# Fetching a context tensor in two halves, and moving the ends of two pipelined blocks, in a one-core gated cross-attention kernel

## The chip, the cores and the metric

The kernel runs on one core of a Trainium2 chip. The metric is the device time of one execution in microseconds (us): before the change 208.58 us, the median of three runs (208.14 to 209.37). The profile shown here is of one further execution, which took 209.84 us; its trace spans 208.0 us from the first instruction to the last. Work is measured on TensorE (PE), VectorE (DVE), ScalarE (ACT), GpSimd (POOL) and on the DMA queue of SyncE (SP).

## The reference, cut to what matters

Eight rows `x` (128 x 256 each) pass through four gated residual stages:

```python
x = x + tanh(g_xattn[0]) * conv_attention(ctx, ctx, layernorm(x), ssm_kernel, D)   # 16 heads of 8
x = x + tanh(g_ffn[0])   * lora_ffn(layernorm(x), ...)       # top-8 router over 64 ranks
x = x + tanh(g_xattn[1]) * int8_cross_attention(layernorm(x), ctx, ...)  # 16 heads of 16, softmax
x = x + tanh(g_ffn[1])   * moe(layernorm(x), ...)            # 8 experts, top 2, and a shared one
```

In the first stage each of 16 heads forms the products `k_i * k_j` of its 8 context channels at each of 256 positions, convolves them causally along the positions with the head's kernel (with `D` on the diagonal), and contracts the outcome with the normalised row. In the third stage rows are quantised to 8 bits, projected, scored against 128 keys, and the scores go through a softmax.

## The kernel before, in words

There is no scheduler. Each engine has its instructions written out in program order, and semaphores carry every dependency; an engine that waits holds back all that stands behind the wait on that engine. "Block" below means one of the eight batch rows (128 tokens x 256).

**Start and head stage.** SP issues the inputs on one queue: the first half of the rows (X, blocks 0 to 3), the whole context (CT, 1024 KB, partition = position within a half, then the two halves of 128 positions, then blocks and channels), the second half of the rows, the Toeplitz form of the kernel of heads 0 and 1 (`lags(0, kern)`), and WKV; then it waits for a small round trip through DRAM (`lagged`) and issues the other heads' Toeplitz forms and the remaining weights. ACT's own queue brings the kernel, constants (CON) and a broadcast row of parameters (ROW). DVE normalises (`stats`, L882 and L885; `shifts`, L891), makes the products of heads 0, 4, 8, 12 (`upper` L341 and `lower` L348, called by `head_products`), adds D to the Toeplitz forms of heads 0 and 1 (`toeplitz`, L852), and scales the transposed queries (`q_out`, L858). POOL makes the products of the other heads with the same two helpers. PE transposes normalised rows (L1314, blocks 0 to 3 ahead of head 0 and 4 to 7 behind it) and runs `convolve(h)` for the 16 heads: three products, L1334 to L1336, of which L1334 and L1335 read only the first half of the positions, and L1336 the second.

**Second stage and first scores.** One loop per engine over steps s = 0 to 10 runs the LoRA stage as a pipeline. Block s enters, block s - 2 is routed (`f_route`, eight small DVE steps, L975 to L992), block s - 3 gets its result added (`f_out`, L997, which sets semaphore x2). The third stage starts inside its last steps: normalising and quantising of blocks 0 to 2 (`a_quant`, L1017 to L1028), and the scores of block 0 (`first_scores`, L1485, in two halves) with their row maxima (`a_max(0, 0)` and `a_max(0, 1)`, L1037) and subtractions (`a_subtract`, L1047).

**Third stage.** A loop over s = 0 to 7 on each engine. PE transposes and projects block s + 2 (`a_transpose` L1459, `a_project` L1465, `a_q_transpose` L1472), scores block s + 1 (`a_scores`, L1498, into the same four PSUM banks for every block, so it waits until DVE and ACT have subtracted the maxima of block s), and turns block s - 1 for the softmax (`a_turn`, L1512). ACT evacuates each of these (`a_zt_` L642, `a_q0_` L648, `a_q_` L654, `a_zq_` L638, `a_exp` L669) and does the last quarter of each block's subtraction (`a_last_subtract`, L664). The wait in `a_scores(b)` is

```python
pe.wait_ge(a_q, 2 * (b + 1)); pe.wait_ge(kbd, 2 * (b + 1))
pe.wait_ge(a_sub, 2 * b);     pe.wait_ge(a_sa, 4 * b)
```

The fourth stage, experts over XBAR-transposed rows, is not touched.

Of the kernel before, what the change touches and what calls it, by code (L numbers as in the profile page):

```python
# [27 lines left out]
P = 128  # L28
# [45 lines left out]
def build(nc, x, ctxr, kern, consts, rows, cols, wff, bt, wkv, wqp, gate, w1, w3, w2, sw1, sw3, sw2, out):  # L74
    with ExitStack() as ctx:
# [3 lines left out]
        def sem(name):  # L79
            return ctx.enter_context(nc.semaphore(name))  # L80
# [133 lines left out]
        L = {n: sem("ld_" + n) for n in ("x0", "x1", "kern", "lag", "g", "ctx", "k0", "k1", "k2", "k3", "con", "row", "col", "wff", "bt", "wkv",  # L214
# [119 lines left out]
        def dve_has(h):  # L334

            return h % 4 == 0

        def upper(eng, h):

            k = CTH[:, :, HD0 * h:HD0 * h + HD0]  # L340
            return eng.tensor_tensor(KV[:, h % RING, :, 0:32].rearrange("p c (i j) -> p c i j", i=4),  # L341
                                     k[:, :, 0:4].unsqueeze(3).to_broadcast([P, AB, 4, 8]),
                                     k.unsqueeze(2).to_broadcast([P, AB, 4, 8]), ALU.mult)

        def lower(eng, h):

            k = CTH[:, :, HD0 * h + 4:HD0 * h + 8]
            return eng.tensor_tensor(KV[:, h % RING, :, 32:48].rearrange("p c (i j) -> p c i j", i=4),  # L348
                                     k.unsqueeze(3).to_broadcast([P, AB, 4, 4]),
                                     k.unsqueeze(2).to_broadcast([P, AB, 4, 4]), ALU.mult)  # L350
# [39 lines left out]
        def _(sp):  # L390
            def lags(n, src):

                lo, hi = TC[n], TC[n + 1]
                sp.dma_start(T[:, lo:hi, :], bass.AP(src.tensor, lo * 384, [[1, P], [384, hi - lo], [1, 2 * P]])
                             ).then_inc(L["k%d" % n], 16)

# [5 lines left out]
            sp.dma_start(CT[:, :, :, :], ctxr).then_inc(L["ctx"], 16)  # L402
            rows_in(1)
            lags(0, kern)
            sp.dma_start(WKV[:, :, :], wkv).then_inc(L["wkv"], 16)
# [3 lines left out]
            lags(3, lagged)  # L409
            sp.dma_start(WFF[:, :, :], wff).then_inc(L["wff"], 16)  # L410
# [27 lines left out]
        def _(pool):  # L438
# [7 lines left out]
            for h in range(NH0):  # L446
                if not dve_has(h):
                    if h >= RING:
                        pool.wait_ge(conv, h - RING + 1)
                    if h == 3:  # L450
                        pool.wait_ge(nmr, 2)
                    upper(nc.gpsimd, h).then_inc(kv_p, 1)
                    lower(nc.gpsimd, h).then_inc(kv_p, 1)
# [101 lines left out]
        def _(act):  # L555
# [187 lines left out]
            for s in range(NB):  # L743
                if s + 2 < NB:
                    a_zt_(s + 2)
# [10 lines left out]
                a_last_subtract(s)  # L756
# [80 lines left out]
        def _(dve):  # L837
# [59 lines left out]
            head_products(0)  # L897
# [4 lines left out]
            shifts(1)  # L902
            toeplitz(1)
# [217 lines left out]
            for s in range(NB + 3):  # L1121
# [16 lines left out]
                if end:  # L1138
                    f_out(s - 3)
# [15 lines left out]
                if s == NB:  # L1155
                    a_max(0, 0)
# [10 lines left out]
            for s in range(NB):  # L1167
# [5 lines left out]
                a_subtract(s, 1)  # L1173
                if new and s >= 1:
                    a_stats(s + 3, 0)
# [127 lines left out]
        def _(pe):  # L1303
# [13 lines left out]
            def convolve(h):  # L1317
# [5 lines left out]
                if dve_has(h):  # L1323
                    pe.wait_ge(kv_d, 2 * (h // 4 + 1))
                else:
                    pe.wait_ge(kv_p, 2 * (h - h // 4))
# [8 lines left out]
                M(two, T[:, h, P:2 * P], kv[:, 0:NB], start=True, stop=False)  # L1335
                M(two, T[:, h, 0:P], kv[:, NB:2 * NB], start=False, stop=True).then_inc(conv, 1)  # L1336
# [283 lines left out]
            for s in range(NB):  # L1620
# [6 lines left out]
                if s + 2 < NB:  # L1627
                    a_project(s + 2)
                if s >= 1:
                    a_turn(s - 1, 1)  # L1630
# [5 lines left out]
                if s + 1 < NB:  # L1636
                    a_scores(s + 1)
# [144 lines left out]
```

## Time and profile before

| what | value |
|---|---|
| median of three runs | 208.58 us |
| the profiled execution | 209.84 us, span 208.0 us |
| PE busy, 0 to 48 us / 48 to 97 / 97 to 116 / 116 to 160 / 160 to 208 | 37.1 / 44.4 / 14.2 / 36.7 / 41.0 us |
| DVE busy in the same stretches | 38.2 / 36.9 / 14.2 / 41.8 / 33.3 us |
| ACT busy in the same stretches | 13.9 / 19.9 / 8.9 / 37.8 / 26.2 us |
| granted TensorE clock in them | 1.00 / 1.00 / 0.73 / 1.00 / 0.98 |
| PE, DVE, ACT, POOL busy over the span | 83, 79, 51, 41% |

The stretches are the head stage, the LoRA stage, the passage into the attention stage, the attention stage, and the experts. The granted clock is a share of 2.4 GHz. A line number is that of the kernel before; one line is one kind of instruction, as named above.

### The profile page before, as it was taken

The numbers are of one execution on the slowest core, as the hardware profiler recorded it, in microseconds if no ns is written. First come the engines' busy times: TensorE is split into PE (matmuls) and PEld (weight loads), VectorE is DVE, ScalarE is ACT, GpSimd is POOL, SyncE is SP. The second block draws the span as 40 slices with busy tenths as digits, with TensorE's granted clock in tenths as the row PEclk, the third lists the DMA queues.
The fourth block names the chain that finished last, engine by engine and source line by source line (L and its number), as shares of the span: only waits on it lengthen the run. The fifth ranks groups of instructions, "written<-read, shape, count | busy, mean of one in ns | idle before, by whom it ended". The sixth has DMA issues, their size and how long they took to land.

```text
span 208.0 us, 3594 instructions
## 1 busy us (share of the span) xinstructions
PE 173.4 (83%) x1156; PEld 110.6 (53%) x1156; DVE 164.3 (79%) x465; ACT 106.7 (51%) x280; POOL 85.3 (41%) x123
## 2 busy tenths in 40 slices
PE   0369999998998998978677968888789988998992
PEld 0226555557574555644245646655657735753660
DVE  0788989995347899997948999999994898577754
ACT  2450153201233243564158869889979885535540
POOL 1385566208295552167303220513222278409400
PEclk9999999999999999999658999999999999999998
DMA  5979962000000000000000000000000036936993
GB/s 170 393 225 367 392 241 80 0 3 0 0 0 2 0 3 2 0 0 0 2 3 0 0 5 0 3 2 3 0 3 0 3 74 130 129 76 113 187 206 101
DMA packets 22625, 15.17 MB, mean 73 GB/s; under 512 B 17648, under 2 KB 21328, under 8 KB 22096
## 3 DMA queue, kind: packets, MB, share of 16 engines
q1 hardware_dynamic: 21968, 13.94, 25.3%
q10 hardware_dynamic: 640, 1.02, 1.3%
q8 instruction: 9, 0.15, 0.3%
q14 instruction: 8, 0.07, 0.1%
HBM read 9.68 MB, written 1.07 MB: 52 GB/s over the span
## 4 chain that ended last, share of the span: by engine, by line
PE 42%; DVE 28%; issue 14%; DMA 6%; ACT 5%; POOL 4%; SPq 0%; DVEq 0%; POOLq 0%
PE PS L1334 5%; PE PS L1336 5%; PE PS L1335 5%; DMA X<-x 4%; PE PS L1422 4%; PE PS L1670 3%; DVE SM L1037 3%; PE PS L1398 3%; PE PS L1356 3%; DVE R L1047 3%; POOL R L507 2%; PE PS L1688 2%; PE PS L1365 2%; DVE T_R L975 2%; DMA R<-R 2%
## 5 line engine op out<-in xcount | busy, mean ns | idle before, releaser
L1037 DVE TENSOR_REDUCE SM<-PS 128x8 f32<-128x1024 f32 x16 | 18.8, 1212 | 3.7 <-PE PS L1498 2.5
L1512 PE MATMUL PS<-CON,R 128*128 128x128 f32 x128 | 19.0, 281 | 1.2 <-ACT R L669 1.2
L476 POOL TENSOR_TENSOR R<-R,CON 128x256 f32<-128x256 f32 x16 | 9.6, 618 | 25.3 <-PE PS L1498 16.2
L507 POOL TENSOR_SCALAR R<-QT,SM 128x256 bf16<-128x256 f32 x32 | 15.8, 511 | 9.9 <-DVE SM L1118 9.6
L341 POOL TENSOR_TENSOR R<-CT 128x512 f32<-128x512 f32 x12 | 13.4, 1113 | 13.6 <-PE PS L1336 7.8
L1277 DVE TENSOR_TENSOR R<-R,PS 128x512 bf16<-128x512 f32 (+1 forms) x17 | 11.6, 682 | 9.0 <-PE PS L1670 4.3
L669 ACT ACTIVATE R<-PS 128x512 f32<-128x512 f32 x32 | 18.4, 602 | 0.4 <-PE PS L1512 0.3
L1670 PE MATMUL PS<-R 128*128 128x512 bf16 x64 | 16.4, 379 | 1.2 <-DMA R<-R 1.2
L1512 PEld LDWEIGHTS PS<-CON,R 128*128 128x128 f32 x128 | 14.5, 143 | 3.7 <-issue 3.2
L567 ACT ACTIVATE LNV<-MV,EPSC 128x1 f32<-128x1 f32 (+1 forms) x22 | 6.5, 295 | 17.7 <-DVE MV L960 11.2
L1334 PE MATMUL PS<-R,T_R 128*128 128x384 f32 x32 | 13.8, 514 | 2.0 <-DVE T_R L852 2.0
L793 ACT ACTIVATE R<-PS 128x512 f32<-128x512 f32 x17 | 10.1, 593 | 10.5 <-PE PS L1670 10.3
L486 POOL TENSOR_TENSOR T_R<-T_R,SWPB 128x256 f32<-128x256 f32 x5 | 3.6, 727 | 28.0 <-ACT T_R L688 28.0
L1047 DVE TENSOR_TENSOR R<-PS,SM 128x1024 f32<-128x1024 f32 (+1 forms) x16 | 14.6, 945 | 0.0
L1688 PE MATMUL PS<-R 128*128 128x256 bf16 (+1 forms) x80 | 13.6, 296 | 0.9 <-DVE R L1277 0.7
L515 POOL TENSOR_TENSOR R<-R 128x1024 f32<-128x1024 f32 x6 | 14.1, 2351 | 0.0
L1335 PE MATMUL PS<-R,T_R 128*128 128x384 f32 x32 | 13.6, 509 | 0.0
L1336 PE MATMUL PS<-R,T_R 128*128 128x384 f32 x32 | 13.6, 509 | 0.0
L1422 PE MATMUL PS<-WFF,T_R 128*128 128x352 f32 x32 | 11.4, 480 | 2.5 <-ACT T_R L618 2.1
L1688 PEld LDWEIGHTS PS<-R 128*128 128x128 bf16 (+1 forms) x80 | 9.0, 116 | 6.6 <-DVE R L1277 3.1
L462 POOL TENSOR_TENSOR R<-R,ROW 128x256 f32<-128x256 f32 x8 | 6.1, 768 | 15.1 <-ACT R L609 15.0
L588 ACT CAST R<-WST 128x2048 bf16<-128x2048 f32 x3 | 5.7, 1898 | 12.8 <-DMA WST<-w 12.8
(155 smaller groups left out, 431.1 us busy)
## 6 DMA issues: line engine op xcount, KB each, us to landing
WST<-w SPq DMA_DIRECT2D x3, 1024.0 KB, 11.2
T_R<-lagged SPq DMA_DIRECT2D x2, 768.0 KB, 7.6
X<-x SPq DMA_DIRECT2D x2, 512.0 KB, 6.8
CT<-ctxr SPq DMA_DIRECT2D x1, 1024.0 KB, 7.4
y<-X SPq DMA_DIRECT2D x8, 128.0 KB, 1.8
WKV<-wkv SPq DMA_DIRECT2D x1, 512.0 KB, 9.7
WQP<-wqp ACTq DMA_DIRECT2D x1, 512.0 KB, 6.2
R<-sw SPq DMA_DIRECT2D x3, 128.0 KB, 4.4
```

The lines of the kernel that those rows point to most:

```text
L507: nc.gpsimd.tensor_scalar(XB[:, u % XS, j, :], MX[:, b, :], GG[:, b, e:e + 1], 1.0, ALU.mult, ALU.mult).then_inc(e_xb, 1)
L515: nc.gpsimd.tensor_tensor(pair[:, :, 0:512], pair[:, :, 0:512], pair[:, :, 512:1024], ALU.add).then_inc(fold, 1)
L669: nc.scalar.activation(ET[:, b % 2, 4 * k:4 * k + 4, :], PS[:, 4 + k % 2, :].rearrange("p (h n) -> p h n", h=4), ACT.Exp).then_inc(a_ex, 1)
L1037: V_.tensor_reduce(MX1[:, b % 2, 8 * c:8 * c + 8], S4[:, 8 * c:8 * c + 8, :], AX.X, ALU.max, negate=True).then_inc(a_mx, 1)
L1047: V_.tensor_tensor(SS[:, a, ks, :], S4[:, ks, :], MX1[:, a, ks].unsqueeze(2).to_broadcast([P, n, P]), ALU.add).then_inc(a_sub, 1)
L1334: M(one, T[:, h, 0:P], kv[:, 0:NB], start=True, stop=True)
L1335: M(two, T[:, h, P:2 * P], kv[:, 0:NB], start=True, stop=False)
L1336: M(two, T[:, h, 0:P], kv[:, NB:2 * NB], start=False, stop=True).then_inc(conv, 1)
L1422: ins = M(PS[:, 6 + b % 2, 0:352], FZT[:, b % 2, k, :], WFF[:, k, :], start=(k == 0), stop=(k == NL - 1))
L1512: ins = TR(PS[:, 4 + k % 2, P * h:P * h + P], SS[:, b % 2, 4 * k + h, :], I)
L1670: ins = M(PS[:, 2 + 2 * (v % 2) + n, :], lhs, rhs, start=(k == 0), stop=(k == NL - 1))
L1688: ins = M(acc(g, j), src[:, P * j:P * j + P], W2[:, e - 1, :] if e >= 1 else SW2, start=(e == 0 and j % 2 == 0), stop=(e == NE), skip_grou ...
```

## The change

Six edits, none of which alters what is computed.

1. CT is fetched as two transfers of 512 KB, one for each half of the positions. The first stays where CT was; the second takes WKV's place behind the Toeplitz form of heads 0 and 1, with a semaphore of its own (ctx1). WKV is issued after the other Toeplitz forms.
2. DVE makes the products of head 0 in two pieces: the first half ahead of the statistics of the second rows, the second half after `shifts(1)` and ahead of `toeplitz(1)`. POOL makes those of head 1 in two pieces. PE waits for the second piece of head 0 only ahead of L1336.
3. `a_max(0, 0)` moves from step 8 of DVE's loop to step 9, and `f_out(6)` (block 6) from the middle of step 9's routing to its end, just ahead of that maximum.
4. `f_out(7)` moves from between the two first subtractions to behind `a_subtract(0, 1)`.
5. ACT's `a_last_subtract(0)` moves ahead of `a_zt_(2)`.
6. PE's `a_scores(1)` moves from behind `a_q_transpose(2)` to ahead of it.

```diff
             rows_in(0)
-            sp.dma_start(CT[:, :, :, :], ctxr).then_inc(L["ctx"], 16)
+            sp.dma_start(CT[:, 0, :, :], ctxr[:, 0, :, :]).then_inc(L["ctx"], 16)
             rows_in(1)
             lags(0, kern)
-            sp.dma_start(WKV[:, :, :], wkv).then_inc(L["wkv"], 16)
+            sp.dma_start(CT[:, 1, :, :], ctxr[:, 1, :, :]).then_inc(L["ctx1"], 16)
             sp.wait_ge(L["lag"], 16)
             lags(1, lagged)
             lags(2, lagged)
             lags(3, lagged)
+            sp.dma_start(WKV[:, :, :], wkv).then_inc(L["wkv"], 16)
...
             pool.wait_ge(L["ctx"], 16)
-            for h in range(NH0):
+            upper(nc.gpsimd, 1, 0, NB).then_inc(kv_p, 1)
+            lower(nc.gpsimd, 1, 0, NB).then_inc(kv_p, 1)
+            pool.wait_ge(L["ctx1"], 16)
+            upper(nc.gpsimd, 1, NB, AB).then_inc(kv_p, 1)
+            lower(nc.gpsimd, 1, NB, AB).then_inc(kv_p, 1)
+            for h in range(2, NH0):
...
             dve.wait_ge(L["ctx"], 16)
-            head_products(0)
+            upper(V_, 0, 0, NB).then_inc(kv_d, 1)
+            lower(V_, 0, 0, NB).then_inc(kv_d, 1)
             stats(1)
...
             toeplitz(0)
             shifts(1)
+            dve.wait_ge(L["ctx1"], 16)
+            upper(V_, 0, NB, AB).then_inc(kv_d, 1)
+            lower(V_, 0, NB, AB).then_inc(kv_d, 1)
             toeplitz(1)
...
-                if end:
+                if end and s <= NB:
                     f_out(s - 3)
...
-                if s == NB:
+                if s == NB + 1:
+                    f_out(s - 3)
                     a_max(0, 0)
...
                 a_subtract(s, 1)
+                if s == 0:
+                    f_out(NB - 1)
...
             for s in range(NB):
+                if s == 0:
+                    a_last_subtract(0)
                 if s + 2 < NB:
                     a_zt_(s + 2)
...
                     a_project(s + 2)
+                if s == 0:
+                    a_scores(1)
```

SP's queue at the start of the program. Before (CT is the context, T_R the Toeplitz forms):

```order
L399 DMA X<-x 128x1024
L402 DMA CT<-ctxr 128x2048
L399 DMA X<-x 128x1024
L394 DMA T_R<-kern 128x2x256
L405 DMA WKV<-wkv 128x1024
L394 DMA T_R<-lagged 128x2x256
L394 DMA T_R<-lagged 128x6x256 x2
```

And of the change:

```order
L399 DMA X<-x 128x1024
L402 DMA CT<-ctxr 128x1024
L399 DMA X<-x 128x1024
L394 DMA T_R<-kern 128x2x256
L405 DMA CT<-ctxr 128x1024
L394 DMA T_R<-lagged 128x2x256
L394 DMA T_R<-lagged 128x6x256 x2
L410 DMA WKV<-wkv 128x1024
```

Half of the context moved from second to fifth place, and WKV from fifth to eighth.

DVE where the LoRA stage passes into attention, before: from the first maximum of block 0 (L1037), through the routing of block 7 (L975 to L992) with block 6's addition (L997) inside it, to the second maximum and the first subtraction (L1047):

```order
L1037 TENSOR_REDUCE SM<-PS 128x8
L975 TENSOR_SCALAR T_R<-T_R 128x32
L977 RECIPROCAL T_R<-T_R 128x32
L979 TENSOR_TENSOR T_R<-T_R,ROW 128x64
L997 SCALAR_TENSOR_TENSOR X<-PS,TG,X 128x256
L983 MAX T_R<-T_R 128x8
L985 MATCH_REPLACE T_R<-T_R 128x64
L987 SCALAR_TENSOR_TENSOR T_R<-T_R 128x64
L990 RECIPROCAL T_R<-T_R 128x1
L992 SCALAR_TENSOR_TENSOR T_R<-PS,T_R 128x64
L1037 TENSOR_REDUCE SM<-PS 128x8
L1047 TENSOR_TENSOR R<-PS,SM 128x1024
```

And of the change, where the same instructions carry line numbers larger by 13 (L1010 is the addition, L1050 the maximum, L1060 the subtraction), from the routing of block 7 to the two subtractions:

```order
L988 TENSOR_SCALAR T_R<-T_R 128x32
L990 RECIPROCAL T_R<-T_R 128x32
L992 TENSOR_TENSOR T_R<-T_R,ROW 128x64
L996 MAX T_R<-T_R 128x8
L998 MATCH_REPLACE T_R<-T_R 128x64
L1000 SCALAR_TENSOR_TENSOR T_R<-T_R 128x64
L1003 RECIPROCAL T_R<-T_R 128x1
L1005 SCALAR_TENSOR_TENSOR T_R<-PS,T_R 128x64
L1010 SCALAR_TENSOR_TENSOR X<-PS,TG,X 128x256
L1050 TENSOR_REDUCE SM<-PS 128x8 x2
L1060 TENSOR_TENSOR R<-PS,SM 128x1024
L1060 TENSOR_TENSOR R<-PS,SM 128x512
```

The routing now comes first and unbroken; the addition and both maxima follow it; the addition of block 7, which stood between the two subtractions, now stands behind them.

PE at the same place, before: the last product of the LoRA stage (L1432, block 7), then the projection of block 2 (L1459, L1465, L1472), the scores of block 1 (L1498) and the first turn of block 0 (L1512):

```order
L1432 MATMUL PS<-BT,T_R 128x256
L1459 MATMUL PS<-IDB,R 128x128 x2
L1465 MATMUL PS<-R 128x256 x2
L1472 MATMUL PS<-CON,T_R 128x128 x2
L1498 MATMUL PS<-R 128x256 x8
L1512 MATMUL PS<-CON,R 128x128 x4
```

And of the change (line numbers larger by 20):

```order
L1452 MATMUL PS<-BT,T_R 128x256
L1479 MATMUL PS<-IDB,R 128x128 x2
L1485 MATMUL PS<-R 128x256 x2
L1518 MATMUL PS<-R 128x256 x8
L1492 MATMUL PS<-CON,T_R 128x128 x2
L1532 MATMUL PS<-CON,R 128x128 x4
```

The scores of block 1 and the last transposition of block 2's query changed places.

## Rows read from the trace of the kernel before

**Rows 1.** The chain that ended last, head stage: start us, us, what

```profile
1.66 9.08 DMA X<-x
...
12.87 1.65 PE PS L1334 x2
...
18.70 0.65 PE PS L1334 x2
```

**Rows 2.** DMA issues: line, KB each, us from issue to landing

```profile
ROW<-rows ACTq DMA_DIRECT2D x1, 302.0 KB, 9.3
```

**Rows 3.** Timeline of the start: start us, us, instruction, idle before and releaser

```profile
1.65 0.46 ACTq L558 DMA_DIRECT2D ROW<-rows  x1
...
5.33 1.40 DVE L882 BATCH_NORM_STATS2 ST<-X 128x6 f32<-128x256 f32 x4 [5.33 <-DMA X<-x]
...
8.62 0.69 DVE L341 TENSOR_TENSOR R<-CT 128x512 f32<-128x512 f32 x1 [0.65 <-DMA CT<-ctxr]
...
9.23 1.26 DVE L348 TENSOR_TENSOR R<-CT 128x256 f32<-128x256 f32 x1
...
12.49 0.32 DVE L852 SCALAR_TENSOR_TENSOR T_R<-CON,ROW,T_R 128x128 f32<-128x128 f32 x1
...
15.13 1.66 DVE L858 TENSOR_SCALAR QT<-PS,TG 128x256 f32<-128x256 f32 x4
```

**Rows 4.** Stretches: length, busy PE, PEld, DVE, ACT, POOL, granted clock, DMA, GB/s

```profile
100.00:100.50 0.50, 0.33 (x4) 0.00 (x0) 0.50 (x2) 0.00 (x0) 0.01 (x1) 0.90 0.00 0
...
110.50:110.75 0.25, 0.09 (x1) 0.10 (x2) 0.25 (x1) 0.25 (x2) 0.25 (x1) 0.72 0.00 0
```

**Rows 5.** Timeline of the passage into attention, DVE

```profile
98.03 1.22 DVE L1037 TENSOR_REDUCE SM<-PS 128x8 f32<-128x1024 f32 x1 [1.18 <-PE PS L1485]
...
99.17 0.17 DVE L975 TENSOR_SCALAR T_R<-T_R 128x32 f32<-128x32 f32 x1
...
99.91 0.48 DVE L997 SCALAR_TENSOR_TENSOR X<-PS,TG,X 128x256 f32<-128x256 f32 x1
...
101.62 1.21 DVE L1037 TENSOR_REDUCE SM<-PS 128x8 f32<-128x1024 f32 x1
...
104.87 0.40 DVE L1017 TENSOR_SCALAR R<-X,MV,RS 128x256 f32<-128x256 f32 x1
...
108.99 2.35 DVE L1037 TENSOR_REDUCE SM<-PS 128x8 f32<-128x1024 f32 x2 [2.49 <-PE PS L1498]
...
114.37 0.41 DVE L1017 TENSOR_SCALAR R<-X,MV,RS 128x256 f32<-128x256 f32 x1 [0.75 <-ACT RS L570]
```

**Rows 6.** The same timeline, ACT

```profile
96.96 0.20 ACT L624 ACTIVATE T_R<-PS 128x32 f32<-128x32 f32 x1 [1.03 <-PE PS L1422]
...
105.57 1.13 ACT L664 ACTIVATE R<-PS,SM 128x128 f32<-128x128 f32 x4
...
106.56 0.83 ACT L654 ACTIVATE R<-PS,COL,WS 128x128 f32<-128x128 f32 x2
...
107.25 0.46 ACT L638 ACTIVATE R<-R 128x256 bf16<-128x256 f32 x1
...
110.23 0.37 ACT L642 COPY R<-PS 128x256 bf16<-128x256 bf16 x1 [2.53 <-PE PS L1459]
```

**Rows 7.** The same timeline, PE

```profile
98.57 0.70 PE L1432 MATMUL PS<-BT,T_R 64*128 64x256 f32 x2 [0.36 <-ACT T_R L629]
...
104.55 0.61 PE L1465 MATMUL PS<-R 128*128 128x256 bf16 x2 [0.46 <-ACT R L642]
...
105.72 0.69 PE L1472 MATMUL PS<-CON,T_R 128*128 128x128 f32 x2 [0.56 <-ACT T_R L648]
...
106.84 2.09 PE L1498 MATMUL PS<-R 32*128 32x256 f32 x16 [0.43 <-ACT R L664]
...
108.87 1.11 PE L1512 MATMUL PS<-CON,R 128*128 128x128 f32 x4
...
109.77 0.42 PE L1459 MATMUL PS<-IDB,R 128*128 128x128 bf16 x2
```

More of the change, by code:

```diff
@@ L211, in build @@
         GG = take(NB * NE).rearrange("p (b n) -> p b n", b=NB)
-        L = {n: sem("ld_" + n) for n in ("x0", "x1", "kern", "lag", "g", "ctx", "k0", "k1", "k2", "k3", "con", "row", "col", "wff", "bt", "wkv",
+        L = {n: sem("ld_" + n) for n in ("x0", "x1", "kern", "lag", "g", "ctx", "ctx1", "k0", "k1", "k2", "k3", "con", "row", "col", "wff", "bt", "wkv",
                                          "wqp", "gate", "w1", "w3", "w2", "sw1", "sw3", "sw2")}
@@ L336, in dve_has, with upper, lower @@
             return h % 4 == 0
[L338 to L350, printed above, removed]
+        def upper(eng, h, lo=0, hi=AB):
+            k = CTH[:, lo:hi, HD0 * h:HD0 * h + HD0]
+            return eng.tensor_tensor(KV[:, h % RING, lo:hi, 0:32].rearrange("p c (i j) -> p c i j", i=4),
+                                     k[:, :, 0:4].unsqueeze(3).to_broadcast([P, hi - lo, 4, 8]),
+                                     k.unsqueeze(2).to_broadcast([P, hi - lo, 4, 8]), ALU.mult)
+        def lower(eng, h, lo=0, hi=AB):
+            k = CTH[:, lo:hi, HD0 * h + 4:HD0 * h + 8]
+            return eng.tensor_tensor(KV[:, h % RING, lo:hi, 32:48].rearrange("p c (i j) -> p c i j", i=4),
+                                     k.unsqueeze(3).to_broadcast([P, hi - lo, 4, 4]),
+                                     k.unsqueeze(2).to_broadcast([P, hi - lo, 4, 4]), ALU.mult)
         def f_bank(b):
@@ L755, in _ @@
                     a_exp(s - 1, 1)
-                a_last_subtract(s)
+                if s >= 1:
+                    a_last_subtract(s)
                 if s + 2 < NB:
@@ L1322, in convolve @@
                     pe.wait_ge(L["k%d" % TC.index(h)], 16)
-                if dve_has(h):
-                    pe.wait_ge(kv_d, 2 * (h // 4 + 1))
+                if h == 0:
+                    pe.wait_ge(kv_d, 2)
+                elif dve_has(h):
+                    pe.wait_ge(kv_d, 2 * (h // 4 + 1) + 2)
                 else:
-                    pe.wait_ge(kv_p, 2 * (h - h // 4))
+                    pe.wait_ge(kv_p, 2 * (h - h // 4) + 2)
                 if h == 2:
@@ L1335, in convolve @@
                 M(two, T[:, h, P:2 * P], kv[:, 0:NB], start=True, stop=False)
+                if h == 0:
+                    pe.wait_ge(kv_d, 4)
                 M(two, T[:, h, 0:P], kv[:, NB:2 * NB], start=False, stop=True).then_inc(conv, 1)
@@ L1635, in _ @@
                     a_turn(s - 1, 3)
-                if s + 1 < NB:
+                if s >= 1 and s + 1 < NB:
                     a_scores(s + 1)
```

## The prediction

> **What bounds the kernel now.** I read the chain that ended last first, then the timelines of the two places that the edits touch. The chain begins with the rows' second half, which lands at 10.74 us (1.66 + 9.08); DVE normalises it, adds D to head 0's Toeplitz form, and PE starts head 0 at 12.87 [rows 1]. From there PE has no gap in the head stage: head 0 and four transposed blocks to 18.70, then a pair of products every 0.65 us [rows 1]. So the whole head stage, and all behind it, hangs on the start at 12.87. The first pair of head 0 took 1.65 us against 0.65 for head 1: by these durations PE ran at 1.2 GHz first and at 2.4 GHz before 18.70.
>
> The second place is the passage into attention. DVE sits idle for 1.18 us before the first maximum at 98.03, and only then routes block 7, from 99.17 to 101.62 [rows 5]; yet the exponential that this routing waits for was there at 97.16 (96.96 + 0.20) [rows 6]. What follows is serial: second maximum, subtractions, last quarter of the subtraction on ACT at 105.57 [rows 6], scores of block 1 at 106.84 to 108.93 [rows 7], maxima of block 1 at 108.99 [rows 5]. ACT then waits 2.53 us, until 110.23, for the transposition of block 3, and DVE waits once more at 114.37 for an ACT result [rows 5, 6]: from 110.23 on ACT is what the next block hangs on. The granted clock falls at about 100.4 and rises at about 110.6 [rows 4], so the products in between ran at 1.2 GHz.
>
> **The start.** X, half 1, is third in the queue before and after, but with 512 KB less ahead of it. X's first half landed at 5.33 and CT at 8.62 [rows 3], 3.29 us for 1024 KB; X's second half, 512 KB, came 2.12 us after CT. If half of CT takes half of its 3.29, X lands 1.65 earlier; if a 512 KB transfer takes the 2.12 that X took, it lands 1.17 earlier (3.29 - 2.12), at 9.57. The Toeplitz addition of head 0 started 1.75 after X's landing (12.49 - 10.74), so it moves to between 10.84 and 11.32. It also waits for ROW, which landed at 10.95 (1.65 + 9.3) [rows 2, 3] and is not moved: 10.95 to 11.32, a gain of 1.17 to 1.54. I take the middle, **1.35**.
>
> The Trainium skill (DMA: Bandwidth & Descriptors, Rules for kernel authors) speaks against splitting: full bandwidth wants at least 1 MiB in a transfer. The rows lean the same way, 2.12 us for half a megabyte against 3.29 for a whole one, and their lower end of 1.17 is what the sum would take by that rule.
>
> What must not come late for this gain to hold: the first pieces of heads 0 and 1 fall into the wait for X (before, DVE's pair for head 0 ran 8.62 to 10.49 beside POOL's) [rows 3], and CT's first half lands about 2.1 us before X. The second half of head 0 is needed only for the third pair of products: two pairs at half pace (twice 0.65 each) take 2.6 us or more from head 0's start at 11.5, so at 14.1 or later. Ahead of it stand all the bytes that had landed before 12.49 in the old order (X, CT, Toeplitz forms 0 and 1), so it lands by then. On DVE two half products are now queued ahead of the second Toeplitz addition, the gates and the query scaling. A whole pair took 1.87 us beside POOL [rows 3], so a half costs about 0.93. The old way from the Toeplitz addition at 12.49 to the fourth scaled query at 16.79 (15.13 + 1.66) was 4.30 us [rows 3]; from 11.14 with 0.93 more it ends at 16.37. Head 1 is due at 17.35 (12.87 + 5.83 - 1.35), and PE's last transposition, which waits for that query, stands just ahead of it. So about half a microsecond of slack covers the insertion, and head 1 starts at 17.35 instead of 18.70. If the second half lands only at 12.49, that slack is used up and little more. WKV, later by three transfers, is read after the heads, some 30 us on; its move costs nothing. The extra DMA issue on SP comes behind those that are urgent. POOL's halves of head 1 are due at 17.35, five microseconds after they can run.
>
> **The passage.** Routing of block 7 starts at 97.2 instead of 99.17, since no maximum stands before it. It took 2.45 us with block 6's addition inside and takes about 2.05 without it (start to start, 0.4 of the 0.48) [rows 5]: 99.25. The addition needs L1432, done at 99.27 (98.57 + 0.70) [rows 7]: just ready, 99.3 to 99.7. First maximum 1.14 (98.03 to 99.17): 100.85. The second maximum, both subtractions and block 7's addition, 3.25 us from 101.62 to 104.87 [rows 5], are the same four pieces in another order: DVE is 0.77 earlier, and `a_subtract(0, 1)` ends near 103.75.
>
> The larger gain is on ACT. `a_last_subtract(0)` ran at 105.57, queued behind two evacuations of block 2 that waited on PE. Now it needs only the second maximum, done at 102.0: 102.05 to 103.15 (1.13) [rows 6]. `a_zt_(2)`, queued behind it, follows to 103.5 (0.37 [rows 6]); PE can hand it its input by then, since block 6's addition, for which PE's transposition of block 2 waits, is done at 99.7 and block 7's last product no longer waits for a late routing. The projection takes 0.61 at the low clock [rows 7], to 104.15, and the scores of block 1 run 104.15 to 106.25 (2.09), 2.7 us earlier. Behind them now waits `a_q_transpose(2)`: 0.69 [rows 7], to 106.95. Then ACT's two bias steps and the rounding of block 3, 1.15 us (106.56 to 107.71) [rows 6], to 108.1; the transposition of block 3, 0.42 [rows 7], 108.5; and ACT's evacuation at 108.55 instead of 110.23. The first turn (1.11) [rows 7] fits beside those ACT steps. From 110.23 on ACT's chain is unchanged, so I take **1.65**. DVE could start the maxima of block 1 at 106.3, 2.7 earlier, but about a microsecond of that turns into a longer wait where it now stands 0.75 at 114.37 [rows 5].
>
> **Sum.** 1.35 + 1.65 = 3.0 us. In the profiled execution 209.84 becomes 206.8 and the span of 208.0 becomes 205.0. That execution lay 1.26 above the median of the runs; against 208.58 the forecast is **205.6 us**. Behind the two places I see nothing tied to an absolute time: the chain meets no further transfer from DRAM, so both shifts should reach the end.
>
> **Rivals.**
> - *The clock stays low in the passage until the old moment, 110.6.* Then after 108.9 the projection of block 3 takes 0.61, and the second turn 1.1 as the first, instead of about half of that at the upper level; of the 1.65, 0.8 is left. Total 2.15, 206.4. For it: the rise came only after 3.8 us of products from 106.84 on; against it: the same products now start 2.7 earlier.
> - *The clock does not fall.* With 1.05 for the scores (half of 2.09) and the other PE steps likewise halved, block 3's evacuation comes near 107.1, 3.1 earlier: total 4.45, 204.1. For it: block 7's routing, two microseconds earlier, gives PE its next work sooner; against it: the fall came at about 100.4, right behind products that are not moved [rows 4].
> - *The start gives 0.65 or less.* Either PE's rise to 2.4 GHz, somewhere between 17 and 18.7, doesn't move with head 0, and head 1 runs at half pace for some 1.2 us, a loss of 0.6; or the second half of CT lands around 13.1. Total 2.3, 206.3. The Trainium skill (TensorE: Matmul & The Clock Gate, Part 1) says that the point of this transition differs between runs of one kernel, which would leave the rise where it was as often as move it. No run here shows it so far.
> - *Both of these shortfalls together, and worse,* about 0.3 + 0.4: 207.9, no change.
> - *Slower: CT's second half is late.* From a landing of 12.4 each microsecond of delay holds DVE's gates, queries and PE's transpositions one for one. At 15.4 the 3.0 are gone; at 16.5 the kernel is 1.1 slower, 209.7. Against it: no more bytes than those that had landed by 12.49 are ahead of it.
>
> **How the numbers follow.** Forecast 0.47, within 205.1 to 206.1; low clock kept 0.19; no fall 0.11; weak start 0.09; both weak 0.09; slower 0.05. Half a per cent, about 1.04 us, is what a measurement here can tell from no change. Faster by more: 0.47 + 0.19 + 0.11 + 0.09 = 0.86; within it 0.09; slower 0.05. The range runs from 204.0 (no fall) to 207.3 (a start of 0.5 and a passage of 0.8); left out are the last two, 0.14, and a little beyond each end.
>
> **What would show it.** X's second half lands between 9.1 and 9.6 and head 0 starts near 11.5; head 1 near 17.35, with no gap on PE before it. Routing of block 7 starts at 97.2 less 1.35; the scores of block 1 end 2.7 earlier than 108.93 beyond that shift, and ACT's evacuation of block 3 comes 1.65 earlier beyond it. DVE's wait for ACT ahead of block 4's normalising grows to about 1.7. The prediction is wrong if PE waits between head 0 and head 1, if a wait on CT appears on DVE ahead of the second piece for more than a microsecond, or if what is gained by the middle of the attention stage is absent at the end.

## The result, and the profile after

The changed kernel takes 207.79 us (median of 20 runs, 207.35 to 209.14), the kernel before 208.69 (20 runs, 208.13 to 209.88): ratio 0.9962, 95% interval 0.9947 to 0.9978. The gain is 0.9 us by the medians and 0.8 by the ratio, where 3.0 were forecast; 205.6 was wrong, and 207.79 lies above the upper end of the range, 207.3. The profiled execution of the change took 207.8 (span 205.9, mean granted clock 0.979), that of before 209.84 (span 208.0, clock 0.971). The run times depend on the mean granted clock. Of 79 runs of the kernel before that stand beside the experiments, the 38 at up to 0.973 have a median of 209.48, 12 at 0.975 one of 208.67, and 29 at 0.978 or more one of 208.14. The change had 5 runs at 0.970 to 0.971 (208.53) and 15 at 0.978 to 0.983 (207.73): 0.95 and 0.41 us less in the same band. Three quarters of its runs lie in the upper band, of the 79 a little over a third, and of five kernels below that keep its passage a tenth to a third of each, so a part of the 0.9 us may come from this mix. The two profiled executions are of different bands, so the 2.1 us between their spans are more than the change made.

The start of the change, from the timeline (start us, us, engine, instruction, idle before it and releaser):

```profile
4.98 1.41 DVE L891 BATCH_NORM_STATS2 ST<-X 128x6 f32<-128x256 f32 x4 [4.98 <-DMA X<-x]
7.86 0.43 DVE L341 TENSOR_TENSOR R<-CT 128x256 f32<-128x256 f32 x1 [0.23 <-DMA CT<-ctxr]
9.91 1.41 DVE L891 BATCH_NORM_STATS2 ST<-X 128x6 f32<-128x256 f32 x4 [1.01 <-DMA X<-x]
12.02 1.65 PE L1352 MATMUL PS<-R,T_R 128*128 128x384 f32 x2 [1.54 <-DVE T_R L861]
13.27 1.12 DVE L861 SCALAR_TENSOR_TENSOR T_R<-CON,ROW,T_R 128x128 f32<-128x128 f32 x1
14.31 0.57 DVE L919 TENSOR_SCALAR TG<-TG 128x4 f32<-128x4 f32 x1
15.13 0.75 DVE L923 TENSOR_SCALAR TG<-TG 128x4 f32<-128x4 f32 x1
15.91 3.23 DVE L867 TENSOR_SCALAR QT<-PS,TG 128x256 f32<-128x256 f32 x8
16.54 1.59 PE L1330 MATMUL PS<-CON,R 128*128 128x128 f32 x8 [0.31 <-DVE QT L867]
17.97 0.81 PE L1352 MATMUL PS<-R,T_R 128*128 128x384 f32 x2
49.27 0.96 PE L1418 MATMUL PS<-CON,R 128*128 128x128 f32 x7 [0.88 <-DVE R L884]
```

X's second half lands at 9.91 instead of 10.74, and head 0 starts at 12.02 instead of 12.87 [rows 1]. Then the gain is used up: the scaled queries (L867) start at 15.91, *later* than the 15.13 of before [rows 3], and PE waits 0.31 us for them. Head 1 starts at 17.97, and the first turn behind the heads (L1418) stands at 49.27. In the profile of before, head 1 and the same turn stood at

```profile
18.53 0.81 PE L1334 MATMUL PS<-R,T_R 128*128 128x384 f32 x2
49.26 0.96 PE L1398 MATMUL PS<-CON,R 128*128 128x128 f32 x7 [0.59 <-DVE R L875]
```

so nothing of the start has reached the end of the head stage. The timeline has head 1 at 18.53 where the chain has 18.70 [rows 1]; below, starts of head 1 are the timeline's. The passage into attention, same view, PE, DVE and ACT:

```profile
96.91 1.13 PE L1505 MATMUL PS<-R 32*128 32x256 f32 x8
97.31 0.39 DVE L988 TENSOR_SCALAR T_R<-T_R 128x32 f32<-128x32 f32 x1 [0.41 <-ACT T_R L630]
102.41 1.14 ACT L670 ACTIVATE R<-PS,SM 128x128 f32<-128x128 f32 x4 [1.07 <-DVE SM L1050]
104.52 2.09 PE L1518 MATMUL PS<-R 32*128 32x256 f32 x16
108.75 0.37 ACT L648 COPY R<-PS 128x256 bf16<-128x256 bf16 x1 [0.38 <-PE PS L1479]
112.90 0.42 DVE L1030 TENSOR_SCALAR R<-X,MV,RS 128x256 f32<-128x256 f32 x1 [1.60 <-ACT RS L576]
```

It begins (first scores, L1505) at 96.91; before it was

```profile
96.85 1.13 PE L1485 MATMUL PS<-R 32*128 32x256 f32 x8
```

The scores of block 1 end at 106.6 instead of 108.93 [rows 7], ACT's evacuation of block 3 comes 1.48 earlier and the normalising of block 4 1.47 earlier [rows 5, 6]. The windows (length, busy PE, PEld, DVE, ACT, POOL, granted clock, DMA, GB/s) put PE at 1.2 GHz from 101.5 to 108.4, 6.8 us, where before it was from 100.4 to 110.6, 10.2 us [rows 4]:

```profile
101.50:102.00 0.50, 0.50 (x3) 0.13 (x2) 0.50 (x1) 0.00 (x0) 0.50 (x2) 0.54 0.00 0
108.00:108.50 0.50, 0.15 (x3) 0.07 (x2) 0.50 (x1) 0.38 (x2) 0.50 (x1) 0.63 0.00 0
```

### The profile page after: what moved, and what is told of

It reads as the page before. It is cut to its first block, busy times and chain, and to the rows that moved or that the text cites. A ratio compares the mean times of both kernels' runs of the same rounds, so it can differ in the third digit from the quotient of the medians.

```text
span 205.9 us, 3599 instructions
## 1 busy us (share of the span) xinstructions
PE 172.7 (84%) x1156; PEld 109.0 (53%) x1156; DVE 166.6 (81%) x467; ACT 106.9 (52%) x280; POOL 86.2 (42%) x125
## 4 chain that ended last, share of the span: by engine, by line
DVE 46%; PE 23%; issue 13%; DMA 6%; ACT 5%; POOL 4%; SPq 0%; DVEq 0%; POOLq 0%
DVE R L880 5%; DVE SM L1050 4%; PE PS L1442 4%; DMA X<-x 4%; PE PS L1692 3%; PE PS L1418 3%; PE PS L1376 3%; DVE R L1060 3%; DVE R L884 3%; DVE R L882 3%; POOL R L513 2%; PE PS L1710 2%; DVE T_R L988 2%; PE PS L1385 2%; DVE R L341 2%
## 5 line engine op out<-in xcount | busy, mean ns | idle before, releaser
L1050 DVE TENSOR_REDUCE SM<-PS 128x8 f32<-128x1024 f32 x16 | 18.8, 1214 | 0.6 <-PE PS L1518 0.6
L341 POOL TENSOR_TENSOR R<-CT 128x512 f32<-128x512 f32 (+1 forms) x13 | 13.5, 1041 | 12.1 <-DMA CT<-ctxr 6.6
L573 ACT ACTIVATE LNV<-MV,EPSC 128x1 f32<-128x1 f32 (+1 forms) x22 | 6.5, 295 | 17.1 <-DVE MV L973 11.5
L1060 DVE TENSOR_TENSOR R<-PS,SM 128x1024 f32<-128x1024 f32 (+1 forms) x16 | 14.5, 948 | 0.0
```

Source lines behind the costliest of these rows:

```text
L341: return eng.tensor_tensor(KV[:, h % RING, lo:hi, 0:32].rearrange("p c (i j) -> p c i j", i=4), k[:, :, 0:4].unsqueeze(3).to_broadcast([P, ...
L1050: V_.tensor_reduce(MX1[:, b % 2, 8 * c:8 * c + 8], S4[:, 8 * c:8 * c + 8, :], AX.X, ALU.max, negate=True).then_inc(a_mx, 1)
L1060: V_.tensor_tensor(SS[:, a, ks, :], S4[:, ks, :], MX1[:, a, ks].unsqueeze(2).to_broadcast([P, n, P]), ALU.add).then_inc(a_sub, 1)
```

## The experiments

Ratios are against runs of the kernel before on the same chip, whose median was 208.69 beside the change, 209.15 beside the kernel before again, the two halves and the paced change, and 208.65 beside the rest.

| run | median us | ratio | 95% interval | clock to 0.973 | clock from 0.978 |
|---|---|---|---|---|---|
| the kernel before (beside the experiments) | | | | 209.48 (38) | 208.14 (29) |
| the change | 207.79 | 0.9962 | 0.9947 to 0.9978 | 208.53 (5) | 207.73 (15) |
| the kernel before, again | 209.34 | 0.9993 | 0.9959 to 1.0026 | 209.68 (6) | 208.03 (4) |
| start edits alone | 209.73 | 1.0016 | 0.9989 to 1.0043 | 209.69 (7) | 209.00 (2) |
| passage edits alone | 208.20 | 0.9945 | 0.9915 to 0.9976 | 208.20 (4) | 207.77 (2) |
| change, POOL paced | 208.35 | 0.9949 | 0.9923 to 0.9975 | 208.46 (6) | 207.56 (4) |
| change, all heads but 0 on POOL | 207.82 | 0.9955 | 0.9930 to 0.9979 | 207.90 (9) | 207.26 (3) |
| change, DVE unhindered at the start | 207.82 | 0.9950 | 0.9924 to 0.9976 | 207.87 (7) | 206.50 (3) |
| rows first | 207.17 | 0.9926 | 0.9896 to 0.9956 | 207.33 (6) | 206.59 (1) |
| passage edits without edit 6 | 208.04 | 0.9964 | 0.9935 to 0.9992 | 208.82 (2) | 207.68 (8) |
| passage edits, wait filled | 206.28 | 0.9880 | 0.9846 to 0.9914 | | |
| change, wait filled | 207.25 | 0.9939 | 0.9914 to 0.9964 | | |
| rows first, wait filled | 205.62 | 0.9843 | 0.9807 to 0.9880 | | |
| the same, all heads but 0 on POOL, not paced | 212.41 | 1.0157 | 1.0121 to 1.0193 | | |

The last two columns are medians of the runs in that band of the mean granted clock, with their number. Some hold few runs, so they lend weight and decide nothing alone.

### Which half paid

**The kernel before, again**, with no edit, for a second profile of it. 

> The kernel before once more, unchanged, for the granted clock of each of its runs. Theory A (the profile of before on which the forecast rested was one with a long stretch at 1.2 GHz): runs fall into two groups by granted clock, about 208.4 us near 0.98 and about 209.5 us near 0.97, and in a run of the first group the scores of block 1 end closer to the start of the passage than the 12.1 us from 96.84 to 108.93. Theory B (the clock has nothing to do with the spread): no relation between clock and time, ratio 1.000 either way.

```profile
13.08 1.65 PE L1334 MATMUL PS<-R,T_R 128*128 128x384 f32 x2 [2.05 <-DVE T_R L852]
16.80 1.04 PE L1314 MATMUL PS<-CON,R 128*128 128x128 f32 x8
17.67 0.81 PE L1334 MATMUL PS<-R,T_R 128*128 128x384 f32 x2
48.40 1.83 PE L1398 MATMUL PS<-CON,R 128*128 128x128 f32 x15 [0.59 <-DVE R L875]
```

Head 0 is 0.21 later than in the first profile, yet head 1 starts 0.86 *earlier* (17.67 against 18.53): the eight transposing products took 1.04 us here and 1.83 there, so PE's clock had risen before them. Head 1 at 18.53 (18.70 in the chain) came of a late rise, and none of the other profiles of this start shows it so late.

**Start edits alone**: the change with edits 3 to 6 undone. 

> The edits of the start alone (context in two halves, pieces, WKV later), the passage as before. Theory A (the head stage is held by DVE, so an earlier start of head 0 is given back before head 15 is done): the heads' last product on DVE ends at about 49.0 us as before, ratio 1.000, within 0.2 us. Theory B (the start gives its 0.8 us and something else loses it later): ratio about 0.996.

```diff
-                if s == NB + 1:
-                    f_out(s - 3)
+                if s == NB:
                     a_max(0, 0)
-                if s == 0:
-                    f_out(NB - 1)
...
-                if s == 0:
-                    a_last_subtract(0)
...
-                if s == 0:
-                    a_scores(1)
```

```profile
12.09 1.65 PE L1346 MATMUL PS<-R,T_R 128*128 128x384 f32 x2 [1.62 <-DVE T_R L858]
17.97 0.81 PE L1346 MATMUL PS<-R,T_R 128*128 128x384 f32 x2
49.28 3.68 PE L1412 MATMUL PS<-CON,R 128*128 128x128 f32 x32 [0.88 <-DVE R L881]
```

Ratio 1.0016: no gain, whatever head 0's 0.8 us. The first turn stands 0.88 us later than in the profile just above.

**Passage edits alone**: the kernel before with edits 3 to 6. 

> The edits of the passage alone, the start as before. Theory A (all of the change's gain is here): ratio about 0.996, the 0.9 us of the whole change, 207.8 us. Theory B (half of it is the start's): ratio about 0.998 to 1.000.

```diff
-                if s == NB:
+                if s == NB + 1:
+                    f_out(s - 3)
                     a_max(0, 0)
+                if s == 0:
+                    f_out(NB - 1)
...
+                if s == 0:
+                    a_last_subtract(0)
...
+                if s == 0:
+                    a_scores(1)
```

```profile
95.81 1.13 PE L1491 MATMUL PS<-R 32*128 32x256 f32 x8
107.76 0.37 ACT L642 COPY R<-PS 128x256 bf16<-128x256 bf16 x1 [0.49 <-PE PS L1465]
112.53 0.41 DVE L1020 TENSOR_SCALAR R<-X,MV,RS 128x256 f32<-128x256 f32 x1 [2.34 <-ACT RS L570]
```

Ratio 0.9945: 1.15 us of the 209.15. With the 0.3 us that the start costs by its ratio, that makes the 0.8 us of the whole (0.0038 of 208.69), so the halves add up within their intervals and the gain is the passage's. From the first scores to the evacuation of block 3 it took 11.95 us (107.76 - 95.81) against 13.38 before (110.23 - 96.85): 1.43 less. To the normalising it took 16.72 (112.53 - 95.81) against 17.52 (114.37 - 96.85): only 0.80 less, as here the clock stayed low until 111.9, 16.1 us behind the first scores, and in that profile of before until 110.6, 13.8 behind them. The second profile of before, low until 112.1, also 16.1 behind, took 17.84 (113.85 - 96.01), and against it the gain is 1.12. The rise with the passage edits alone:

```profile
111.50:112.00 0.50, 0.50 (x6) 0.29 (x8) 0.00 (x0) 0.50 (x3) 0.00 (x0) 0.57 0.00 0
```

### What held the start

**POOL paced**: the change, with POOL's products of heads 7, 9 and 13 waiting for DVE's own of heads 4, 8 and 12. 

> The whole change, with POOL held back so that its products of heads 7, 9 and 13 start only after DVE's products of heads 4, 8 and 12, and no two run side by side in the heads. Theory A1 (the start is lost in DVE's products, stretched by POOL's beside them): DVE's pairs of heads 4, 8 and 12 take 1.0 us again instead of 1.4, 2.3 and 1.8, the heads end 0.7 us earlier, ratio to before about 0.993. Theory A2 (DVE's own work alone fills the stage): the heads end within 0.2 us of 49.0 and the ratio stays at 0.996.

```diff
                     if h == 3:
                         pool.wait_ge(nmr, 2)
+                    if h in (7, 9, 13):
+                        pool.wait_ge(kv_d, {7: 6, 9: 8, 13: 10}[h])
```

The groups of DVE's products between 17 and 52 us (line, tile, count | busy us, mean ns | idle before and its releaser), first of before, then of the change, then of this run:

```profile
L871 DVE TENSOR_TENSOR R<-PS,QT 128x512 f32<-128x512 f32 x16 | 10.9, 683 | 1.4 <-PE PS L1336 1.4
L341 DVE TENSOR_TENSOR R<-CT 128x512 f32<-128x512 f32 x3 | 2.0, 679 | 0.0
L348 DVE TENSOR_TENSOR R<-CT 128x256 f32<-128x256 f32 x3 | 1.2, 416 | 0.0
```

```profile
L880 DVE TENSOR_TENSOR R<-PS,QT 128x512 f32<-128x512 f32 x16 | 10.9, 679 | 0.0
L341 DVE TENSOR_TENSOR R<-CT 128x512 f32<-128x512 f32 x3 | 3.3, 1090 | 0.0
L348 DVE TENSOR_TENSOR R<-CT 128x256 f32<-128x256 f32 x3 | 2.5, 833 | 0.0
```

```profile
L341 DVE TENSOR_TENSOR R<-CT 128x512 f32<-128x512 f32 x3 | 2.4, 800 | 0.0
```

In the change DVE's three pairs cost 2.6 us more than before (5.8 against 3.2), since POOL's now run beside them (with POOL held back, the L348 rows are at 412 ns again), and DVE's wait for PE, 1.4 us, is gone: in the heads DVE has become the bound. Pacing shortens the mean of its first products from 1090 to 800 ns and gives back 0.5 us in the trace (first turn at 48.78). Its ratio, 0.9949, can't be told from the change's.

**All heads but 0 on POOL**, for the same question from the other side. 

> The whole change, with all heads but head 0 multiplied on POOL. Theory A1 (POOL's products beside DVE's stretch the heads): with no DVE products left the heads end at 48.5 to 48.8, as with the pacing of three heads, ratio about 0.995: the start is then bound by the queries at 17.97. Theory A2 (DVE's own work bounds the stage even with pacing): they end clearly before that, ratio 0.993.

```diff
-            return h % 4 == 0
+            return h == 0
...
-            head_products(4)
...
-                    pe.wait_ge(kv_p, 2 * (h - h // 4) + 2)
+                    pe.wait_ge(kv_p, 2 * h + 2)
```

```profile
L880 DVE TENSOR_TENSOR R<-PS,QT 128x512 f32<-128x512 f32 x16 | 11.0, 687 | 3.1 <-PE PS L1353 3.0
```

DVE now waits 3.0 us for PE, head 1 still starts at 17.97, and the first turn stands at 48.70, as with pacing. With DVE free, PE is the bound again: a DVE free of its pairs gives about half a microsecond, and the rest was lost ahead of head 1.

**DVE unhindered at the start**: the paced kernel, with POOL held from head 2 on until the first query is scaled. 

> The whole change, with POOL's products of head 2 and later held until DVE has written its first scaled query, and those of heads 7, 9 and 13 as in the run before. Theory A (the start was lost because POOL's products beside DVE stretch its Toeplitz addition of head 1 and its gates, so that PE waits for the queries): the addition of head 1 takes 0.35 us and not 1.12, the fourth scaled query is done near 16.0 and not 17.5, PE's wait of 0.3 to 0.5 us for it is gone, head 1 starts between 17.1 and 17.9 depending on when PE's clock rises, ratio about 0.992 to 0.994. Theory B (the two half products that DVE now makes ahead of the queries are enough by themselves): the fourth query still comes after 17.0, head 1 near 17.9, ratio 0.995 as with the pacing of three heads alone.

```diff
+            pool.wait_ge(qt, 1)
             for h in range(2, NH0):
```

```profile
13.35 0.34 DVE L864 SCALAR_TENSOR_TENSOR T_R<-CON,ROW,T_R 128x128 f32<-128x128 f32 x1
13.61 0.16 DVE L922 TENSOR_SCALAR TG<-TG 128x4 f32<-128x4 f32 x1
14.22 1.66 DVE L870 TENSOR_SCALAR QT<-PS,TG 128x256 f32<-128x256 f32 x4
16.14 1.82 PE L1333 MATMUL PS<-CON,R 128*128 128x128 f32 x8
17.80 0.81 PE L1355 MATMUL PS<-R,T_R 128*128 128x384 f32 x2
```

The second Toeplitz addition is back from 1.12 to 0.34 us, the gate's first step from 0.57 to 0.16, the queries begin 1.69 us earlier than in the change, and PE waits for nothing. So POOL beside DVE was what delayed them. Not all of the 1.69 us had been lost by the change, as POOL stretched the gates in the kernel before too, whose first step is there

```profile
13.52 1.00 DVE L906 TENSOR_SCALAR TG<-TG 128x4 f32<-128x4 f32 x1
```

From the gates' start to the queries it took 1.61 us before, 1.60 in the change and 0.61 here. The second Toeplitz addition took 0.26 from its start to the next step before, 1.04 in the change and 0.26 here: its 0.78 us are what the change had lost on DVE.

Head 1 nevertheless starts at 17.80: the transposing products ran at 1.2 GHz (0.42 us each), so now the late rise of the clock took the time. In the change itself the clock did not hold head 1: there these products took 0.28 to 0.29 us each, close to the 0.27 of the second profile of before, but came in pairs 0.39 us apart, with the queries. And in the version "the change, wait filled" below, whose clock rose in head 0's third pair (1.27 us against 1.49), PE then waits 0.61 us for a query and head 1 starts at 17.93. The ratio, 0.9950, can't be told from the 0.9949 of the paced change, from which this run differs by the hold alone; in both bands of the clock its median is lower, 207.87 and 206.50 against 208.46 and 207.56, by 0.6 and 1.1 us, on 7 and 3 runs.

**Rows first**: both halves of X ahead of any context, DVE's pair for head 0 behind the row statistics, its second half behind the Toeplitz additions, POOL's products only once DVE has done head 0's; paced as above. 

> As a version to use: both halves of the rows ahead of both halves of the context in the queue; DVE makes statistics, shifts, the first piece of head 0, both Toeplitz additions and the gates before it waits for the second half of the context; POOL makes head 1 in one piece after DVE's head 0 and is paced in heads 7, 9 and 13. Theory A (what the start gains is set by what DVE must do before the queries): the second rows land below 8 us, head 0 starts near 10.9, the queries no longer hold PE, head 1 starts at 16.7 or earlier, the heads end 0.8 us before those of the passage alone, ratio about 0.990. Theory B (DVE's whole work bounds the stage): head 1 starts near 16.7 but the heads end no earlier than 48.2, ratio 0.994.

```diff
             rows_in(0)
+            rows_in(1)
             sp.dma_start(CT[:, 0, :, :], ctxr[:, 0, :, :]).then_inc(L["ctx"], 16)
-            rows_in(1)
...
             pool.wait_ge(L["ctx1"], 16)
-            upper(nc.gpsimd, 1, NB, AB).then_inc(kv_p, 1)
-            lower(nc.gpsimd, 1, NB, AB).then_inc(kv_p, 1)
-            for h in range(2, NH0):
+            pool.wait_ge(kv_d, 4)
+            for h in range(1, NH0):
```

```profile
15.96 0.81 PE L1351 MATMUL PS<-R,T_R 128*128 128x384 f32 x2
47.48 3.68 PE L1417 MATMUL PS<-CON,R 128*128 128x128 f32 x32 [0.59 <-DVE R L883]
```

Head 1 starts at 15.96, 2.0 us earlier than in the change, and 1.8 of them are left at the first turn. Ratio 0.9926: the start can pay once neither DVE nor the clock takes the gain, though this interval still overlaps those of the change and of the passage edits alone (0.9945).

### What the passage owes to the clock

**Without edit 6** (the scores of block 1 back behind the transposition of block 2's query; the other passage edits alone). 

> The edits of the passage without the sixth, so that the scores of block 1 stand behind the last transposition of block 2's query again. Theory A (as worked out ahead: the move brings the maxima of block 1 forward by a microsecond and block 3's evacuation by half of one): half a microsecond slower than the passage alone, ratio 0.997. Theory B (the move only trades one wait for another, since ACT holds the next block): ratio 0.9945 as the passage alone, or lower.

```diff
-                if s == 0:
-                    a_scores(1)
-                if s >= 1 and s + 1 < NB:
+                if s + 1 < NB:
```

```profile
108.21 0.37 ACT L642 COPY R<-PS 128x256 bf16<-128x256 bf16 x1 [2.17 <-PE PS L1465]
```

The evacuation comes 12.15 us behind the first scores (96.06), against 11.95 with edit 6. The intervals, 0.9935 to 0.9992 and 0.9915 to 0.9976, overlap, and by band its medians lie 0.62 above and 0.09 below: that edit 6 is worth anything isn't shown by the times. In the traces, this one, with a low stretch of 6.8 us, has the evacuation 12.15 and the normalising 16.39 us behind the first scores, and the two with edit 6 and a stretch as long (the change, DVE unhindered) 11.84 and 15.98 to 15.99, so some 0.3 to 0.4 us speak for it.

**Wait filled**: the passage edits alone, and eight transpositions of a constant, which nothing reads, put on PE behind the transposition of block 2, where PE waits for ACT. 

> The edits of the passage alone, and on PE eight more transpositions of the constant block (results unused) behind the transposition of block 2, where PE waits for ACT. They change nothing that is computed. Theory A (the length of the stretch at 1.2 GHz costs time, and PE's pause there prolongs it): the stretch is about 7 us and not 10, and the time falls by 0.7 us against the passage alone, ratio 0.991. Theory B (only the placement of the products matters, or the filler itself gets in the way): ratio 0.9945 to 0.998.

```diff
                 if s + 2 < NB:
                     a_transpose(s + 2)
+                if s == 0:
+                    for n in range(8):
+                        TR(PS[:, 5, P * (n % 4):P * (n % 4) + P], CON[:, 0:P], I)
```

```profile
95.63 1.13 PE L1491 MATMUL PS<-R 32*128 32x256 f32 x8
100.45 1.04 PE L1633 MATMUL PS<-CON 128*128 128x128 f32 x8
103.08 1.15 PE L1504 MATMUL PS<-R 32*128 32x256 f32 x16
110.31 0.41 DVE L1020 TENSOR_SCALAR R<-X,MV,RS 128x256 f32<-128x256 f32 x1 [0.67 <-ACT RS L570]
```

The granted clock is 1.000 over the whole span, as in five of its six runs (the sixth, at 0.983, took 209.06 and is outside the ratio); the scores take 1.15 us instead of 2.09, and the passage 14.68 instead of 16.72. Ratio 0.9880: the eight useless products are worth about as much again as the four passage edits.

**The change, wait filled**: the same filler. 

> The whole change as it was, plus the eight filling transpositions. Theory A (two things cost the change its forecast, the start's loss and the stretch at 1.2 GHz in the passage): with the stretch gone the passage gives some 2 us more and the ratio is about 0.988 to 0.990; what is left to the forecast of the passage is then on the other side of it. Theory B (the stretch is no more than a companion): ratio 0.996 as the change.

```profile
102.25 1.92 PE L1647 MATMUL PS<-CON 128*128 128x128 f32 x8
104.45 1.15 PE L1518 MATMUL PS<-R 32*128 32x256 f32 x16
```

Here the clock fell at 100.9, ahead of the filler, which ran at 1.2 GHz (1.92 against 1.04), and had risen by the scores, 1.15 us again. Mean granted clock 0.988, ratio 0.9939, hardly below the change's 0.9962, and the intervals overlap: the same filler that gave 0.0065 to the passage edits alone gives 0.0023 here. Why the fall came ahead of the filler in this version is open. The trace shows more than the time: the passage took 14.79 us (111.64 - 96.85) against 15.99 in the change, and the span is 1.3 us shorter (204.6 against 205.9), but the medians differ by 0.5. In every run of the four filled versions the device time exceeds the span by 2.4 to 3.0 us, in every run of the others by 1.75 to 1.93. So some 0.7 us of what the filler gives is lost outside the span; why isn't known.

### Both, and one too many

**Rows first, wait filled.** 

> As a version to use: the kernel with both halves of the rows first in the queue, plus the eight filling transpositions on PE in the passage. Theory A (start and passage gains add): 0.9926 and 0.988 against before, of which the passage's own 0.9945 is in both, make 0.986. Theory B (the filler holds the clock only at the moment at which the passage came in that run): in a part of the runs the clock falls as before, and the ratio is 0.990 or above.

Ratio 0.9843, interval 0.9807 to 0.9880, 205.62 us: better than both kernels, 3.0 us under the one before. That the start adds to the filled passage isn't shown: the interval overlaps that of the passage edits filled (0.9880), and the first turn stands at 48.18 here, at 48.04 there. Head 1 starts at 16.57 (at 15.96 without the filler, which stands far behind it: the clock's rise again), the passage takes 14.68, and the clock is 0.99 to 1.00 in every run.

**The same, with all heads but 0 on POOL** (the diff of that experiment above, and POOL's pacing in heads 7, 9 and 13 left out). 

> As a version to use: rows first, filled, and all heads but head 0 multiplied on POOL, so that DVE makes no products after head 0. Theory A (with an early start DVE's work bounds the heads): the heads end with PE, head 1's start + 15 x 1.935 + 1.5 us, near 46.5 and not 47.5, ratio about 0.981. Theory B (PE or the early start bounds them): as the run with DVE's products, 0.986.

```profile
26.98 7.97 DVE L940 CAST IDB<-CON 128x128 bf16<-128x128 f32 x1
27.01 1.03 POOL L341 TENSOR_TENSOR R<-CT 128x512 f32<-128x512 f32 x1
...
34.27 0.61 POOL L348 TENSOR_TENSOR R<-CT 128x256 f32<-128x256 f32 x1
...
36.63 0.98 PE L1346 MATMUL PS<-R,T_R 128*128 128x384 f32 x1 [5.15 <-DVE R L881]
```

Slower, 1.0157. One cast on DVE, 0.36 us in the run above, took 7.97 us and ended with the last of ten POOL products that ran back to back beside it; PE behind it waited 5.15 us, and its products then took 1.49 us a pair, where they had taken 0.81 ahead of the wait. Where POOL paused 0.33 us between pairs (all heads on POOL in the change), the cast took 0.47.

## Why the prediction was wrong

**The step that failed is the start**: "about half a microsecond of slack covers the insertion, and head 1 starts at 17.35 instead of 18.70". Forecast 1.35 us, measured nothing (1.0016, at best 0.2 us by its interval). Four things went into it.

- *The landing.* X came 0.83 earlier, not 1.17 to 1.65; in six profiles of the new start DVE has it at 9.75 to 10.03, in five of the old one at 10.66 to 10.97. Half of CT took 2.88 us behind X's first half (4.98 to 7.86), where all of it had taken 3.29 [rows 3]: half the bytes, seven eighths of the time. I had bounded the price by halving a row and by X's row, and both were too low.
- *DVE ahead of the queries.* By the prediction's working the queries start at 14.71 (16.37 - 1.66); they start at 15.91, and PE waits. Of the 1.20 us, 0.51 are the landing's (head 0's Toeplitz addition at 11.65, not 11.14), and 0.78 the second Toeplitz addition's. I priced the two half products beside POOL (0.93; they gave 0.19 of it back) but left the addition behind them at its old duration, and beside POOL it took 1.12 instead of 0.34. The gates, also stretched, were so in the old row already. Holding POOL back undoes the addition's stretch. The half microsecond of slack could not cover 1.20, and head 1 was held by the queries. The Trainium skill (SBUF — State Buffer, Who interferes with whom) says that VectorE and GpSimd share one pair of ports as an exclusive lock; the stretched rows agree with it, and so does the 7.97 us cast, held back over ten POOL products in a row.
- *The clock's rise.* The gap of 5.83 us from head 0 to head 1, on which 17.35 rested, was of an execution with a late rise; in the chains of four other profiles without the start edits it is 4.70 to 4.92. These five have head 0 at 12.77 to 13.08, and head 1 at 18.53 in the first but at 17.31 to 17.73 in the other four, all ahead of the change's 17.97. The rival at 0.09 had the rise stay where that row has it, with head 1 at half pace; that the row itself was late I did not weigh. The Trainium skill (TensorE: Matmul & The Clock Gate, Part 1) has the point of the rise vary between runs; these rows agree, by more than a microsecond.
- *DVE in the heads.* That "PE has no gap in the head stage" was true, and not enough for "all behind it, hangs on the start": DVE had waited 1.4 us for L1336 in some 30, less than the 2.6 that POOL's products beside its own now cost it, and it became the bound, 0.5 to 0.6 us by the two runs that relieve it.

**The passage held in its mechanism, and its size depends on the clock.** Routing of block 7 first, ACT's quarter of the subtraction straight behind the second maximum, scores of block 1 ending 2.3 earlier (2.7 forecast), block 3's evacuation 1.54 earlier counted from the first scores (1.65), the wait ahead of block 4's normalising 1.60 (1.7): each stands in the trace of the change. Of the four edits only the sixth was taken out by itself, so what each of the others is worth isn't shown. How much remains by the normalising goes with the clock: against the first profile of before, 0.80 where it stayed low for 10.2 us as there (passage edits alone), the size that the rival "the clock stays low" gave, though 1.12 against the second; 1.53 where it was low for 6.8 (the change's profile); 2.84 where it never fell. The forecast of 1.65 took the middle case as the rule; the runs give 1.15 us with an interval from 0.5 to 1.8.

So 3.0 became 0.8: the start nothing, or 0.3 lost, for 1.35, the passage about 1.15 for 1.65. Against the signs the prediction named, "the prediction is wrong if PE waits between head 0 and head 1" is the one that came true, and the signs of a working start are all missed: X at 9.91 and not 9.1 to 9.6, head 0 at 12.02 and not near 11.5, head 1 at 17.97 and not near 17.35. That POOL beside DVE delayed the queries, and that head 1 waited for them, is shown by the traces and by the run with POOL held back; what this cost in time is seen only in that run's medians by band, not in its ratio. How much of the forecast 1.35 was lost to the base row's late rise isn't settled: with POOL held back head 1 moved by only 0.17 us, since a late rise then held it, and no run here sets the rise by itself.

## What to carry to other kernels

Before a gain ahead of a full engine is counted through a stage, look at the second busiest engine there: its idle time, less what the change adds to its work, is all that can come through. Here 1.4 us of idle time met 2.6 us of stretch. Work moved next to GpSimd's is priced by rows in which both run, and so is everything queued behind it. A base duration on TensorE from one profile may hold a late or an early clock; take it from two profiles. And look whether a wait of TensorE can be filled before its neighbours are reordered.

## What was not expected of the hardware

- A DVE cast of 128x128 took 7.97 us instead of 0.36 beside ten POOL products without a pause; where POOL paused 0.33 us between pairs, it took 0.47.
- Eight transpositions, 1.04 us in all, in a wait of PE, kept the granted clock at 1.000 where it had been low for 6.8 to 10.2 us, and took 1.4 us off beyond the passage edits (0.9945 to 0.9880 of 208.65); in another version the clock fell ahead of them and they gave 0.5, which is not clear of noise. With them the device time exceeds the trace's span by 2.4 to 3.0 us instead of 1.75 to 1.93.
- The time of one kernel moves with the mean granted clock: 209.48 at 0.962 to 0.973 and 208.14 at 0.978 or more, before. The stretch at 1.2 GHz in the passage came in three lengths: 10.2 us (both profiles of before, start alone, passage alone, paced, all heads but 0 on POOL, rows first), 6.8 (the change, passage without edit 6, DVE unhindered) and 3.4 (the change filled, and the last version).
